# One projection moved ahead of two transposes and a product in a fused Mamba and expert kernel

## The diff under test

Projection 0 of the next group, with the waits in front of it, moves from the end of TensorE's step to behind the transposes of y's tile 0. The transposes of tile 2 write PSUM bank 7 instead of bank 5, and the wait of projection 1 for the copies out of those transposes asks for one copy less.

```diff
-        T2_BANK = (6, 4, 5)
+        T2_BANK = (6, 4, 7)
...
                     if q == 1:
-                        at_least(pe, t2_ev, 3 * (group.n - 1))
+                        at_least(pe, t2_ev, 3 * (group.n - 1) - 1)
...
                 turn_y(0)
+                if valid(p3) and valid(nxt):
+                    at_least(pe, lg_read, p3.n + 1)
+                if isinstance(group.n, int) and group.n == 1:
+                    pe.wait_ge(sc_b, 2)
+                if isinstance(group.n, int) and group.n == 2:
+                    pe.wait_ge(sc_v, SC_ROUTER + 1)
+                proj(nxt, 0)
                 turn_y(1)
                 if valid(group):
...
                     last.then_inc(G_mm, 1)
                 turn_y(2)
-                if valid(p3) and valid(nxt):
-                    at_least(pe, lg_read, p3.n + 1)
-                if isinstance(group.n, int) and group.n == 1:
-                    pe.wait_ge(sc_b, 2)
-                if isinstance(group.n, int) and group.n == 2:
-                    pe.wait_ge(sc_v, SC_ROUTER + 1)
-                proj(nxt, 0)
```

## What the kernel has to compute

```python
h = concat([patches(x) @ tok_W.T + tok_b, txt], axis=1)
h = h + mamba(layernorm(h))
h = h + moe(layernorm(h))

# mamba: the scan runs over the 16 samples, the positions are its batch
zxbcdt = x_t @ W_in                       # z 384, x 384, B 64, C 64, dt 6
xBC = silu(xBC * w_last + conv_b)
dt = softplus(dt + dt_bias); dA = exp(dt * A)
state = state * dA + (dt * x) B
y = (state . C + D * x) * silu(z)
out = (y * rsqrt(mean(y*y) + EPS) * norm_w) @ W_out

# moe: route = argmax of a softmax over 9 experts; an expert is
# gelu(x @ W1 + b1) @ W2 + b2, mixed with expert 0's output by the routing probability
```

## Where the time went without the edit

| what | value |
|---|---|
| time, median of 3 runs | 1431.34 us (1430.17 to 1432.13) |
| the profiled execution's own time | 1434.4 us |
| its span | 1432.7 us |
| TensorE matmul busy | 1309.4 us, 91% |
| VectorE busy | 951.6 us, 66% |
| ScalarE busy | 874.1 us, 61% |
| GpSimd busy | 714.9 us, 50% |
| of 400 to 500 us: TensorE, VectorE, ScalarE, GpSimd | 94.97, 87.82, 87.34, 75.66 us |

### One profiled run, no edit

The page is one execution under the profiler, slowest core; times in us unless marked ns, Lnnn a source line. Parts: engine busy times, 40 slices in busy tenths (PEclk is TensorE's granted clock), DMA queues, the critical chain, the costliest instruction groups (busy, mean ns, idle before and its releaser), DMA issues.

```text
span 1432.7 us, 34454 instructions
## 1 busy us (share of the span) xinstructions
PE 1309.4 (91%) x11551; PEld 1104.0 (77%) x11551; DVE 951.6 (66%) x2323; ACT 874.1 (61%) x1610; POOL 714.9 (50%) x848
## 2 busy tenths in 40 slices
PE   5986899999999999999778899999969999999996
PEld 5974677777777777777656677778859999999995
DVE  3865878888888889888645777444435555545553
ACT  2312578888888888887545444555535565556553
POOL 5002567777777777777400655000035566566653
PEclk9998999999999999999879999999989999999998
DMA  8975213333333332221223222323323232233330
GB/s 200 250 200 157 74 43 105 108 117 121 121 119 108 119 109 76 78 83 67 92 79 98 79 80 80 105 79 104 92 65 87 85 86 84 80 90 89 85 92 21
DMA packets 110133, 143.52 MB, mean 100 GB/s; under 512 B 11554, under 2 KB 89229, under 8 KB 109878
## 3 DMA queue, kind: packets, MB, share of 16 engines
q1 hardware_dynamic: 96936, 109.60, 25.4%
q0 software_dynamic: 12992, 32.28, 8.4%
q10 hardware_dynamic: 80, 0.00, 0.0%
HBM read 95.11 MB, written 48.45 MB: 100 GB/s over the span
## 4 chain that ended last, share of the span: by engine, by line
PE 55%; DVE 16%; issue 9%; DMA 7%; ACT 6%; POOL 4%; SPq 1%; DVEq 0%; POOLq 0%; ACTq 0%
PE ps L1863 12%; PE ps L1814 8%; PE ps L1661 4%; PE ps L1883 4%; PE ps L1884 4%; PE ps L1885 4%; PE ps L1683 3%; DVE arena L1242 3%; DMA arena<-in_L_ffn_W_dram 2%; PE ps L1695 2%; PE ps L1827 2%; PE ps L1829 2%; PE ps L1828 2%; PE ps L1665 2%; POOL arena L834 2%
## 5 line engine op out<-in xcount | busy, mean ns | idle before, releaser
L1551 DVE SCALAR_TENSOR_TENSOR arena<-arena,g_scale 128x512 f16<-128x512 f32 x159 | 119.2, 750 | 135.5 <-ACT arena L1024 135.5
L843 POOL DMA_INDIRECT arena<-ffn_rows,arena x106 | 109.5, 1033 | 190.3 <-issue 190.0
L1021 ACT ACTIVATE arena<-ps,inv_h 128x512 f32<-128x512 f32 x159 | 107.3, 675 | 156.2 <-PE ps L1863 156.2
L1863 PE MATMUL ps<-arena,w_all 128*128 128x256 f16 x1590 | 186.1, 275 | 2.0 <-DVE arena L1561 2.0
L1511 DVE SCALAR_TENSOR_TENSOR arena<-arena,g_scale 128x768 f16<-128x768 f32 (+1 forms) x90 | 92.0, 1031 | 133.6 <-ACT arena L1011 133.6
L1008 ACT ACTIVATE arena<-ps,inv_h 128x768 f32<-128x768 f32 (+1 forms) x90 | 79.9, 888 | 152.9 <-PE ps L1814 152.9
L1863 PEld LDWEIGHTS ps<-arena,w_all 128*128 x1590 | 154.9, 98 | 22.7 <-issue 2.5
L1814 PE MATMUL ps<-arena,w_all 128*128 128x384 f16 (+1 forms) x900 | 159.4, 330 | 12.5 <-DMA arena<-n_cols 12.5
L851 POOL DMA_INDIRECT out_dram<-arena x106 | 107.5, 1014 | 125.9 <-DVE arena L1567 107.6
L1883 PE MATMUL ps<-w_all,arena 128*128 x636 | 156.5, 246 | 1.0 <-DVE arena L1567 1.0
L1884 PE MATMUL ps<-w_all,arena 128*128 x636 | 156.5, 246 | 0.0
(11 more groups left out here) (288 smaller groups left out, 3333.1 us busy)
## 6 DMA issues: line engine op xcount, KB each, us to landing
ffn_rows<-arena SPq DMA_DIRECT2D x30, 576.0 KB, 3.6
arena<-in_txt_dram SPq DMA_DIRECT2D x128, 96.0 KB
arena<-in_L_ffn_W_dram SPq DMA_DIRECT2D x18, 576.0 KB, 5.9
w_all<-in_x_dram SPq DMA_DIRECT2D x16, 588.0 KB
n_cols<-arena SPq DMA_DIRECT2D x30, 288.0 KB, 3.2
arena<-n_cols SPq DMA_DIRECT2D x30, 288.0 KB, 3.2
ffn_rows<-arena SPq DMA_DIRECT2D x29, 289.5 KB, 2.7
arena<-ffn_rows SPq DMA_DIRECT2D x29, 288.0 KB, 2.9
```

Of the source, the lines that this page charges most:

```text
L1551: dve.scalar_tensor_tensor(g_lo[t.par][:, cs, :], g32[i].rearrange("p (c t) -> p c t", c=2), g_scale[:, 0:1], g_hi[t.par][:, cs, :], ALU.m ...
L1863: last = nc.tensor.matmul(o, W[0:n, bass.ds(e, 1), c * P:(c + 1) * P], r, start=m == 0, stop=m == 4)
```

## A guess before measuring

In the 22 weight-splitting steps a chain of waits, no single engine, was taken to bound the kernel. About 0.67 us a pair gave 7 us for 11 pairs, plus 0 to 1 us later; 6 us taken: 1437.3 us, between 1427 and 1443.

## Timing with the edit

Run time went up by 0.52%.

The changed kernel takes 1440.27 us (median of 14 runs, 1433.70 to 1445.36) beside 1432.79 us for the kernel before in the same comparison: a ratio of 1.0052, 95% interval 1.0038 to 1.0067, so 7.5 us slower. Its profiled execution has a span of 1436.9 us, 4.2 us more than that of before.

The account below looks back on a forecast made before the run.

Parts of the forecast that it names:

- The main cause: In the 22 weight-splitting steps, projection 0 (1.64 us) ahead of tile 1's transposes delays ScalarE's copy and what follows on the chain.
- Step with conversions on ScalarE: Tile 1's transposes end about 450.1, ScalarE's copy starts 0.2 us later, on the chain up to exponential and decay.
- Step with conversions on VectorE: Tile 1's transposes start 1.13 us later; the softmax exponential ends at 469.44, 0.47 us after VectorE wanted it.
- Sum: Over the steps that split expert weights: a pair costs about 0.67 us, 11 pairs give 7 us; 6 us taken.
- The 8 steps after them: After the weight-splitting steps TensorE is full and later copies eat ScalarE's slack: 0 to 1 us lost in all.
- The rival forecast: VectorE has hidden slack; TensorE's 0.52 us idle per pair counts: 11 pairs give about 6 us back, 1425.5 us; chance 0.22.

## Afterwards

### Why the prediction was right in its direction and total, and where its steps missed

The prediction said 1437.3 us, slower; 1440.27 us was measured, 0.52% above the kernel before (interval 0.38% to 0.67%).

**The main cause is as forecast.** The projection of 1.64 us, put in front of tile 1's transposes, makes ScalarE wait for them, and ScalarE works in a fixed order: behind the copy of tile 1 stand the softmax exponential, two squares, a weight conversion and the exponential of the cumulative sums. In the step that also converts weights on ScalarE, everything behind the copy came 0.42 us later and the step took 18.93 us in place of 18.51: that is 0.42 of the 0.51 us that a pair of steps lost. In the other step, which converts them on VectorE, the copy's wait for TensorE grew from 0.52 to 1.63 us, and yet the step lost only 0.09 us. With TensorE's order left as changed and only ScalarE's exponential and squares put ahead of that copy, the kernel took 1431.27 us beside 1432.35 for the kernel before, ratio 0.9993 (0.9976 to 1.0010). With the bank and the relaxed wait changed and nothing moved it took 1432.24 us. So the bank costs nothing, and it is the delayed copy that costs. That ScalarE's new order would not also speed up the kernel before was not tried; what speaks against it is that with it both steps are as long as before, and not shorter.

The two kinds of step, measured from ScalarE's last copy of the split transposes to the same copy in the next step (us; read at the exponentials of the cumulative sums a pair can differ by 0.01):

| kernel | step converting on ScalarE | step converting on VectorE | pair |
|---|---|---|---|
| before | 18.51 | 19.16 | 37.67 |
| changed | 18.93 | 19.25 | 38.18 |
| only bank and wait changed | 18.50 | 19.16 | 37.66 |
| projection behind tile 1's transposes | 18.50 | 19.28 | 37.78 |
| changed, ScalarE's exponential ahead of the copy | 18.70 | 19.19 | 37.89 |
| changed, the squares ahead | 18.54 | 19.25 | 37.79 |
| changed, both ahead | 18.51 | 19.19 | 37.70 |

**Step with conversions on ScalarE: 0.2 us forecast, 0.42 measured.** The chain of waits went where it was said: copy, squares, conversion, exponential, decay. The size was read too small. Counted from the end of the copies of the split transposes, ScalarE's copy of tile 1 was taken to move from 2.02 to 2.19 us. It moved from 1.91 to 2.31 us: both readings were about 0.1 us off, in opposite directions. This step holds most of the loss. It is gone when the squares stand ahead of the copy, and half of it when only the exponential does.

**Step with conversions on VectorE: 0.47 us forecast, 0.09 measured.** The forecast took the softmax exponential to come 1.13 us later and VectorE's chain to slip by what it has to wait for it. VectorE did wait 0.49 us. But its chain had slack that the forecast did not see: the last of its softmax instructions, over three elements a partition, had taken 0.68 us beside GpSimd's products and ended with them (470.07 and 470.05 us). Coming later, it took 0.16 us, and the decay came 0.09 us later instead of 0.47. GpSimd, which the forecast left out, was delayed too: its scaling and its power wait for ScalarE's squares, ran beside VectorE's weight split and took 0.73 and 1.93 us in place of 0.20 and 0.88. That cost nothing: with the exponential alone put ahead of the copy the power still took 1.93 us and the step 19.19 us, and with the squares alone it took 0.88 us and the step 19.25.

**Sum: 0.67 us a pair and 7 us for eleven (7.4 by its own terms).** Measured 0.51 us a pair, 37.67 to 38.18, or 5.6 us for eleven. One term was less than half of what was measured and the other five times too large, so that the sum came near is partly luck, and so is the total: beside the pairs the profiled execution has falls of the clock, which were left out, and a gain in the later steps, where a loss was forecast.

**The 8 steps after them: 0 to 1 us of loss forecast, 2.0 us of gain found** (125.80 to 123.80 us over seven intervals). This step failed. It took TensorE for full there; but in three of those steps TensorE idled 0.66 to 0.69 us in front of tile 1's transposes, and the projection now fills that time: TensorE's busy time over the seven intervals is 122.66 us before and 122.41 after.

**Left out: TensorE's clock.** The projection runs earlier, so TensorE reaches the split transposes earlier, while GpSimd, on which they wait, is later. The longer of these waits grew from 0.70 to 1.33 us. Behind it the granted clock fell to 0.50 three times in the profiled execution between 200 and 570 us, about 1.6 us each; before it did not fall there. With 0.66 us of that wait filled by matmuls whose result is overwritten, no fall was left and the kernel took 1438.11 us, ratio 1.0042 (1.0028 to 1.0056), where the changed kernel has 1.0052 (1.0038 to 1.0067). The falls are shown in the traces and their part in the median is not; most of the loss remains without them.

**The rival forecast**, that TensorE's filled idle time counts and gives 6 us back, fell in the steps that split weights: with ScalarE freed, a pair took 37.70 us, no less than before. Its first half, that VectorE has slack which the chain hides, was true: about 0.4 us in every pair. In the later steps its filled idle time did count, 2.0 us in all.

**Open.** With the projection one place later, behind tile 1's transposes, a pair was back at 37.79 us and the clock held, yet the kernel took 1437.00 us, ratio 1.0031 (1.0012 to 1.0050). Its profile puts the rest in the first steps of the stage, 5.9 us, with 7.6 us more at the lower clock than in the kernel before. Whether these steps also hold part of the changed kernel's loss in other executions was not tried; in its profiled one they cost nothing.

### What to carry to other kernels

An instruction moved forward on one engine delays whatever it passes, and what that costs is read from the queue of the engine that consumes the passed result: everything behind the consumer in its fixed order waits too, whether it needs the result or not. A wait that shows on the chain need not cost its length, as an instruction behind it can have been slowed by a neighbour and take less when it starts later: take the cost from the length of the step. Before moving work forward, look for which consumers stand first in a queue with independent work behind them, and move that independent work ahead as well. Idle time filled at one place comes back as a longer wait at the next, and on TensorE that wait can cost clock.

### What the runs showed of the hardware

- TensorE's granted clock fell from 1.00 to 0.50 (2.4 to 1.2 GHz) behind waits of 1.25 to 1.42 us in a stream otherwise close to full, but only behind some of them: three times in the changed kernel, once each with ScalarE reordered in one of three ways. A wait of 1.52 us in the changed kernel had none. Waits of 0.83 us and less, in the same steps of the kernel before, had no fall behind them. At the lower clock a pair of 384-column matmuls took 0.85 us against 0.49. The Trainium skill, "TensorE: Matmul & The Clock Gate", Part 1: The HAM clock gate, states two levels, half and full, set by how busy the array was lately; the trace agrees, with 0.50 and 1.00.
- A GpSimd power over three elements a partition took 0.88 us by itself and also when it started at 470.41, ahead of a VectorE instruction that started at 470.46; started inside VectorE's 1.41 us weight split it took 1.93 us, and the scaling before it, inside the 1.01 us split, 0.73 us in place of 0.20. The Trainium skill, "GPSIMD Engine Reference", 1. Specifications, says that GpSimd shares its SBUF interfaces with VectorE and contends with VectorE instructions that have two SBUF inputs; both splits have two, and the trace agrees for what started inside them, with 1.93 against 0.88 us.
- It goes the other way too: a VectorE instruction over three elements a partition (L1373) took 0.68 us when it started inside GpSimd's products, and ended 0.02 us behind them; started 0.06 us before their end it took 0.16 us.
